# Mamba block: delta and u computed on GpSimd instead of VectorE, and the tile loops written out

**Trace summary.** One profiled execution on the slowest core, in us unless ns is written; L12 is line 12 of the kernel. 1 busy time (PEld: TensorE's weight loads), 2 busy tenths in 40 slices (PEclk: granted clock), 3 DMA queues, 4 the chain that ended last, 5 costly groups with the idle time before them and its releaser, 6 DMA issues. The chain is left out here.

```text
span 3371.5 us, 56768 instructions
## 1 busy us (share of the span) xinstructions
PE 2990.9 (89%) x17184; PEld 2371.4 (70%) x17184; DVE 2767.8 (82%) x3864; ACT 2038.3 (60%) x3310; POOL 1692.5 (50%) x1813
## 2 busy tenths in 40 slices
PE   6888997897897888888889756999999999999998
PEld 3667676666676766666767644888787878787886
DVE  2999999999999998999999965677777777676765
ACT  5877876776786786787777633444444444444443
POOL 2565565465466456556546531444444444444444
PEclk8999998998999999999999987999999999999999
DMA  1223233323232332322332240000000000000000
GB/s 42 54 61 81 51 70 70 68 65 68 60 65 67 69 63 59 80 56 65 70 63 64 63 130 19 13 20 20 21 20 25 21 21 20 21 20 20 26 13 19
DMA packets 67377, 162.23 MB, mean 48 GB/s; under 512 B 4128, under 2 KB 53536, under 8 KB 54240
## 3 DMA queue, kind: packets, MB, share of 16 engines
q0 software_dynamic: 13824, 100.67, 14.8%
q1 hardware_dynamic: 53216, 57.41, 5.2%
HBM read 40.62 MB, written 16.78 MB: 17 GB/s over the span
## 5 line engine op out<-in xcount | busy, mean ns | idle before, releaser
L614 DVE TENSOR_TENSOR_SCAN stage<-stage,bx_ps 128x512 f32<-128x512 f32 x1024 | 1227.2, 1207 | 102.6 <-PE ht_ps L658 62.5
L658 PE MATMUL ht_ps<-ident,stage 128*128 128x128 f32 x4096 | 658.3, 286 | 183.3 <-DVE y_acc L600 167.1
L334 POOL TENSOR_SCALAR stage<-u_t,bc 128x512 f32<-128x512 f32 x1024 | 708.7, 813 | 136.9 <-PE bx_ps L658 101.1
L658 PEld LDWEIGHTS bx_ps<-ident,stage 128*128 128x128 f32 x4096 | 505.3, 147 | 321.5 <-issue 197.6
L468 ACT ACTIVATE stage<-delta,a_neg 128x512 f32<-128x512 f32 x1024 | 695.5, 717 | 34.8 <-DVE stage L614 29.0
L658 PE MATMUL bx_ps<-ident,stage 128*128 128x128 f32 x4096 | 652.8, 284 | 69.5 <-POOL stage L334 34.6
L1098 POOL TENSOR_TENSOR stage<-stage 128x512 f32<-128x512 f32 x256 | 335.7, 1311 | 744.4 <-DVE stage L1372 433.0
L658 PEld LDWEIGHTS ht_ps<-ident,stage 128*128 128x128 f32 x4096 | 491.4, 147 | 240.6 <-DVE y_acc L600 149.8
L1378 DVE TENSOR_TENSOR f_a_parts<-stage,f_a_parts 128x512 fp32r<-128x512 f32 x256 | 245.5, 959 | 215.9 <-ACT f_a_parts L1179 215.8
L321 POOL DMA_DIRECT2D part_sum<-part x96 | 84.8, 883 | 616.2 <-ACT part L485 571.7
L485 ACT ACTIVATE part<-ht_ps,bc 128x512 f32<-128x512 f32 x384 | 261.8, 682 | 211.8 <-PE ht_ps L658 206.2
(11 more groups left out here) (158 smaller groups left out, 4714.3 us busy)
## 6 DMA issues: line engine op xcount, KB each, us to landing
part_sum<-part POOLq DMA_DIRECT2D x96, 1024.0 KB, 7.1
stage<-x_between SPq DMA_DIRECT2D x32, 512.0 KB, 4.1
xs<-in_x SPq DMA_DIRECT2D x16, 512.0 KB, 3.9
xr<-in_x SPq DMA_DIRECT2D x16, 512.0 KB, 4.0
x_between<-xr SPq DMA_DIRECT2D x16, 512.0 KB, 3.0
out<-stage SPq DMA_DIRECT2D x16, 512.0 KB, 2.9
w_in<-in_w_in SPq DMA_DIRECT2D x1, 1024.0 KB, 6.0
stage<-in_w_gate SPq DMA_DIRECT2D x1, 1024.0 KB, 5.0
```

Source lines behind the costliest of these rows:

```text
L334: nc.gpsimd.tensor_scalar(v[:, n % 2, j], u_t[:, par, j], bc[:, par, j, n:n + 1], 1.0, ALU.mult, ALU.mult).then_inc(v_ready, 1)
L614: nc.vector.tensor_tensor_scan(h[:, n % 2, i], da[:, n % 2, i], bx_ps[i][:, :], 0.0, ALU.mult, ALU.add).then_inc(scan_done, 1)
L658: last = nc.tensor.transpose(out[:, i * P:(i + 1) * P], b, ident[:, :])
```

**Old kernel.**

- time, median of 3 runs: 3368.47 us (3367.58 to 3370.41)
- profiled execution: its time, its span: 3373.41 us, 3371.5 us
- TensorE busy: 2990.9 us (89%)
- VectorE busy: 2767.8 us (82%)
- ScalarE busy: 2038.3 us (60%)
- GpSimd busy: 1692.5 us (50%)
- TensorE busy in 1122 to 1244 us: 108.08 us of 122
- GpSimd additions of the convolution (L296): 192 of them, mean 1170 ns
- GpSimd multiplications for v (L334): 1024 of them, mean 813 ns

**Reference program.**

```python
xz = x @ W_in.T                      # x is layer-normalised
xc, z = split(xz); xc = silu(causal_conv(xc, K=4) + conv_b)
dBC = xc @ W_x.T                     # 64 columns for delta, 16 Bm, 16 Cm
delta = softplus(dBC[..., :64] @ W_dt.T + b_dt)
deltaA = exp(delta[..., None] * A)   # A: 512 channels x 16 states
BX = delta[..., None] * Bm * xc[..., None]
hs = scan over time: h = deltaA * h + BX
y = einsum('bldn,bln->bld', hs, Cm) + Dp * xc
out = y * silu(z) @ W_out.T          # then layernorm and residual
```

**Patch.** Delta and u (unit places 50, 54, 57, 59) go from VectorE's `prep` to GpSimd's, at places 49, 53, 56, 58. One copy of ScalarE and one statistics piece of VectorE get other places. The loops over tiles and over the feed-forward groups are written out in both stages. The tables of which state is summed by which engine are written in another form (`SHARED`, `on_act`, `on_dve`), with the same states as before for each of the four units.

```diff
-PART = (0, 1, 4, 7, 9, 11, 13)
+SHARED = ((0, 1, 4, 7, 9, 11, 13), (0, 1, 4, 7, 9, 11, 13), (0, 1, 4, 7, 9, 11, 13), (0, 1, 4, 7, 9, 11, 13))
...
-def over_tiles(eng, count, step):
+def over_tiles(count, step):
     step(0, 0, 0)
     step(1, 1, 1)
-    with eng.Fori(2, count - 3, 2) as i:
+    for i in range(2, count - 2, 2):
         step(i, 0, None)
         step(i + 1, 1, None)
...
-        SILU, DT_COPY, BC_COPY = (38, 44, 54)
+        SILU, DT_COPY, BC_COPY = (38, 45, 54)
...
-        DELTA = (50, 54, 57, 59)
+        DELTA = (49, 53, 56, 58)
...
-        STATS2 = (39, 44, 49, 50)
+        STATS2 = (42, 44, 49, 50)
...
         # GpSimd, prep(s, par, q)
+                if q in DELTA:
+                    c = DELTA.index(q)
+                    if begun(UNITS * (s - 1)):
+                        pool.wait_ge(da_ready, UNITS * (s - 1))
+                    pool.wait_ge(ln_ready, DC * s + c + 1)
+                    nc.gpsimd.tensor_tensor(delta[:, par, c], sp_relu[:, c], sp_abs[:, c], ALU.add).then_inc(delta_ready, 1)
+                    pool.wait_ge(delta_ready, DC * s + c + 1)
+                    nc.gpsimd.tensor_tensor(u[:, c], delta[:, par, c], xc[:, par, c], ALU.mult).then_inc(u_ready, 1)
...
         # VectorE
-            def prep(s, par, q):
-                if q in DELTA:
-                    c = DELTA.index(q)
-                    if begun(UNITS * (s - 1)):
-                        dve.wait_ge(da_ready, UNITS * (s - 1))
-                    dve.wait_ge(ln_ready, DC * s + c + 1)
-                    nc.vector.tensor_tensor(delta[:, par, c], sp_relu[:, c], sp_abs[:, c], ALU.add).then_inc(delta_ready, 1)
-                    dve.wait_ge(delta_ready, DC * s + c + 1)
-                    nc.vector.tensor_tensor(u[:, c], delta[:, par, c], xc[:, par, c], ALU.mult).then_inc(u_ready, 1)
...
         def over_groups(main):
-            def run(eng):
-                main(0, 0, 0)
-                main(1, 1, 1)
-                with eng.Fori(2, GROUPS - 3, 2) as m:
-                    main(m, 0, None)
-                    main(m + 1, 1, None)
+            main(0, 0, 0)
+            main(1, 1, 1)
+            for m in range(2, GROUPS - 2, 2):
+                main(m, 0, None)
+                main(m + 1, 1, None)
...
```

More of the change, by code:

```diff
@@ L30, with shared, on_act, on_dve @@
 EPS = 1e-5
-PART = (0, 1, 4, 7, 9, 11, 13)
+SHARED = ((0, 1, 4, 7, 9, 11, 13), (0, 1, 4, 7, 9, 11, 13), (0, 1, 4, 7, 9, 11, 13), (0, 1, 4, 7, 9, 11, 13))
+TURNS = len(SHARED[0])
 DIRECT = 1
-WHOLE = tuple(n for n in range(NS) if n not in PART)
-LATER = tuple(n for n in PART if n != DIRECT)
-SUM_AT = {0: 3, 4: 6, 7: 9, 9: 11, 11: 13, 13: 15}
+LATER = tuple(k for k in range(TURNS) if k != DIRECT)
+SUM_AT = (3, 6, 9, 11, 13, 15)
 LAG = 1
-YS, PS, SUMS = DC * len(WHOLE), DC * len(PART), len(LATER)
+YS, PS, SUMS = DC * (NS - TURNS), DC * TURNS, len(LATER)
 LORA_SCALE = 2.0
+def shared(n, i):
+    return n in SHARED[i]
+def on_act(n, i):
+    return sum(shared(*divmod(t, DC)) for t in range(DC * n + i))
+def on_dve(n, i):
+    return DC * n + i - on_act(n, i)
+def turn_done(k):
+    return max(on_act(SHARED[i][k], i) for i in range(DC)) + 1
 def begun(count):
@@ L234, in taken @@
         def taken(m, n, i):
-            if n in PART:
-                return part_ready, PS * m + DC * PART.index(n) + i + 1
-            return y_done, YS * m + DC * WHOLE.index(n) + i + 1
+            if shared(n, i):
+                return part_ready, PS * m + on_act(n, i) + 1
+            return y_done, YS * m + on_dve(n, i) + 1
         def in_bank(s, at):
@@ L270, in main @@
                     sp.dma_start(xr[:, :, :], row(x_v, m - 1)).then_inc(xr_loaded, 16)
-            over_tiles(sp, SEQS, main)
+            over_tiles(SEQS, main)
             sp.wait_ge(ht_done, UNITS * SEQS)
@@ L313, in add_parts @@
             def add_parts(m, n):
-                for k, late in enumerate(LATER):
-                    if SUM_AT[late] == n:
-                        pool.wait_ge(part_ready, PS * m + DC * (PART.index(max(late, DIRECT)) + 1))
+                for k, turn in enumerate(LATER):
+                    if SUM_AT[k] == n:
+                        pool.wait_ge(part_ready, PS * m + turn_done(max(turn, DIRECT)))
                         if begun(SUMS * m + k):
@@ L320, in add_parts @@
                         pass_waits(pool, pool_passed)
-                        nc.gpsimd.dma_start(part_sum[:, :, :], part[:, k % 2], accum_op=ALU.add).then_inc(part_added, 16)
+                        nc.gpsimd.dma_start(part_sum[:, :, :], part[:, (SUMS * m + k) % 2], accum_op=ALU.add).then_inc(part_added, 16)
             def main(m, par, edge):
@@ L355, in _ @@
                 prep(0, 0, q)
-            over_tiles(pool, SEQS, main)
+            over_tiles(SEQS, main)
             add_parts(SEQS - 1, NS)
@@ L474, in scaled @@
                 scale = bc[:, par, i, NS + n:NS + n + 1]
-                if n == DIRECT:
+                turn = SHARED[i].index(n)
+                if turn == DIRECT:
                     to = part_sum[:, i]
@@ L479, in scaled @@
                 else:
-                    k = LATER.index(n)
-                    to = part[:, k % 2, i]
+                    k = LATER.index(turn)
+                    to = part[:, (SUMS * m + k) % 2, i]
                     if begun(SUMS * m + k - 1):
@@ L498, in main @@
                             ms, t = behind(m, DC * n + i)
-                            if t // DC in PART:
+                            if shared(t // DC, t % DC):
                                 scaled(ms, par if DC * n + i >= DC + LAG else 1 - par, t // DC, t % DC)
@@ L523, in _ @@
                 decay(0, 0, 0, i)
-            over_tiles(act, SEQS, main)
+            over_tiles(SEQS, main)
             for t in range(UNITS - DC - LAG, UNITS):
-                if t // DC in PART:
+                if shared(t // DC, t % DC):
                     scaled(SEQS - 1, 1, t // DC, t % DC)
@@ L593, in add @@
                 dve.wait_ge(ht_done, at + 1)
-                if n == WHOLE[0]:
+                before = [k for k in range(n) if not shared(k, i)]
+                if not before:
                     if begun(DC * m):
@@ L598, in add @@
                 else:
-                    dve.wait_ge(y_done, YS * m + DC * (WHOLE.index(n) - 1) + i + 1)
+                    dve.wait_ge(y_done, YS * m + on_dve(before[-1], i) + 1)
                     nc.vector.scalar_tensor_tensor(y_acc[:, i], ht_ps[i % 2][:, :], scale, y_acc[:, i],
@@ L603, in main @@
             def main(m, par, edge):
-                first, last = edge == 0, edge == SEQS - 1
+                first = edge == 0
                 ahead = edge in (None, 0, 1)
@@ L617, in main @@
                             ms, t = behind(m, DC * n + i)
-                            if t // DC in WHOLE:
+                            if not shared(t // DC, t % DC):
                                 add(ms, par if DC * n + i >= DC + LAG else 1 - par, t // DC, t % DC)
@@ L623, in main @@
                             late(m - 2, DC * n + i)
-                        if not last:
-                            prep(m + 1, 1 - par, DC * n + i)
                         if ahead:
@@ L634, in _ @@
             for q in range(PIECES):
-                prep(0, 0, q)
-            for q in range(PIECES):
                 norm(1, q)
             dve.wait_ge(bc_ready, 1)
-            over_tiles(dve, SEQS, main)
+            over_tiles(SEQS, main)
             for t in range(UNITS - DC - LAG, UNITS):
-                if t // DC in WHOLE:
+                if not shared(t // DC, t % DC):
                     add(SEQS - 1, 1, t // DC, t % DC)
@@ L782, in _ @@
                 prep(0, 0, q)
-            over_tiles(pe, SEQS, main)
+            over_tiles(SEQS, main)
             for t in range(UNITS - DC - LAG, UNITS):
@@ L1045, in over_groups @@
         def over_groups(main):
-            def run(eng):
-                main(0, 0, 0)
-                main(1, 1, 1)
-                with eng.Fori(2, GROUPS - 3, 2) as m:
-                    main(m, 0, None)
-                    main(m + 1, 1, None)
[L1052 to L1055, removed]
+            main(0, 0, 0)
[3 more added lines that the diff above has]
+                main(m + 1, 1, None)
+            main(GROUPS - 2, 0, GROUPS - 2)
+            main(GROUPS - 1, 1, GROUPS - 1)
+            main(GROUPS, 0, GROUPS)
         def on(edge):
@@ L1079, in main @@
                     sp.dma_start(row(out_v, m - 1), o[:, :, :]).then_inc(y_stored, 16)
-            over_groups(main)(sp)
+            over_groups(main)
             sp.wait_ge(y_stored, 16 * GROUPS)
@@ L1104, in main @@
                         nc.gpsimd.tensor_tensor(o[:, :, :], o[:, :, :], xr[:, :, :], ALU.add).then_inc(y_ready, 1)
-            over_groups(main)(pool)
+            over_groups(main)
         @block.scalar
@@ L1221, in _ @@
             silu_of(0, 0, 0)
-            over_groups(main)(act)
+            over_groups(main)
         @block.vector
```

(4 more changed lines are left out.)

**Effect.** Change in run time: -2.4%.

| | before | after |
|---|---|---|
| time, median (4 runs each) | 3369.44 us | 3289.52 us |
| ratio, 95% interval | | 0.9763 (0.9746 to 0.978) |
| profiled execution: its span | 3371.5 us | 3287.7 us |
| start of the feed-forward weights' conversion on ScalarE (end of the Mamba stage) | 2019.9 us | 1948.4 us |
| from there to the end | 1351.6 us | 1339.3 us |

What follows compares the result with a forecast made beforehand. The prediction took VectorE to bound the Mamba tile and TensorE the feed-forward loop. From 3368 us it took 90 for the move, 33 for the Mamba loop and 2 for the feed-forward loop: 3243 us, range 3185 to 3325.

Steps and rivals of the forecast that it cites:

- VectorE limits the Mamba tile, and the long addition is a wait for GpSimd: Middle Mamba tile: VectorE busy about 113 of 122 us; a 4.89 us delta addition is held up by eight GpSimd multiplications.
- 145 us leave VectorE: Mamba stage: delta and u, 6.9 + 2.8 = 9.7 us a tile, leave VectorE; 145 us over 15 tiles.
- 3.7 us a tile come back as waits, net 90 us: Mamba tiles: waits for v and TensorE's work take back part of 9.7 us, leaving net 6 us a tile, 90 in 15.
- late v: Mamba tile: GpSimd, waiting in order for ScalarE's logarithms, delivers products v late two or three times a tile; 3 us.
- 0.7 us of TensorE: Mamba tile: TensorE, busy about 105 of 122 us, leaves little room and takes another 0.7 us.
- 33 us in the Mamba stage: Mamba loop turns: TensorE stands 7.2 us for issue, the scan behind it 6.5 us, five times; writing out saves 33 us.
- 2 us in the feed-forward stage: Feed-forward loop turns: no gap of note on TensorE, which bounds that loop; writing it out saves 2 us.
- the two other small pieces moved: ScalarE's copy and VectorE's statistics piece at other places: claimed to bring nothing.
- The way to the other side: Mamba tiles: v late four times by 3 us, 35 us more, and issue stalls cancelling the 33; about 3403 us; slower 0.08.

**Why the prediction was right in direction, and where a term was off.**

**The main cause of the outcome.** The kernel went from 3369.4 to 3289.5 us, 80 us, for two reasons of the same size. Writing the loops out is worth 40 us: alone it gave 3330.8 us. Moving delta and u from VectorE to GpSimd is worth the other 41 us on top of that, because VectorE, the busiest engine of the Mamba stage, has less to do: 134.4 us less in the stage, of which 93.4 us come back as idle time, and the stage ends 41.0 us earlier (1989.4 and 1948.4 us). The largest single part of what VectorE is rid of was a wait: one addition a tile had stood 4.8 us behind a row of eight GpSimd multiplications. With delta and u left on VectorE and only that addition placed two units earlier, ahead of the row, the kernel took 3267.0 us, 64 us below the loops alone. So removing the wait is enough for the whole gain of the move, and the changed kernel is 22 us slower than it need be.

**VectorE limits the Mamba tile, and the long addition is a wait for GpSimd (right).** The prediction read one addition of 4.89 us as VectorE held up by GpSimd on its way to SBUF, the memory that both read. Cut to 16 of 512 columns, the addition still lasted 4.28 us and ended within 0.03 us of GpSimd's row, while its three neighbours fell to about 0.15 us. The Trainium skill, in "SBUF — State Buffer", section "Who interferes with whom", says that a VectorE instruction with two SBUF inputs contends with a GpSimd instruction that reads SBUF; by that rule the addition waits, and the traces agree (4.80 us where 0.66 is usual). The Trainium skill, in "SBUF — State Buffer", section "SBUF: two separate sides", says that whichever of the two starts first keeps the shared pair of ports for the whole instruction while the other blocks. Here the wait went beyond one instruction of 0.7 us: it lasted to the end of a row of eight.

**145 us leave VectorE (right by its records).** With the loops written out in both, VectorE's additions and multiplications of 100.5 and 44.3 us went, 144.8 us. Its records overlap a little, so that its busy time in the Mamba stage fell by 134.4 us.

**3.7 us a tile come back as waits, net 90 us (the step that failed: a mis-sized term).** The prediction forecast 90 us from the move and it brought 41 (35 with the loops kept), less than half. VectorE's idle time before its scans rose by 90 us against the loops alone, from 75.4 to 165.5 us: 6 us for each of 15 tiles, where 3 us of late v and 0.7 us of TensorE had been set down. The late v itself was sized well: TensorE's waits for GpSimd's products, between 223 and 1880 us, rose from 24.2 us (45 waits) to 75.1 us (71), which is 51 us where 3.7 us a tile make 55. What was not foreseen is that VectorE stands longer than that once it is relieved, mostly until TensorE has transposed states back (23.0 us of its idle time with the loops alone, 100.2 us in the changed kernel). Some of that may still be late v, since TensorE does its work in one fixed order; it was not told apart.

VectorE's time in the Mamba stage shows where the rest went, all with the loops written out:

| | VectorE busy | VectorE idle | end of the stage |
|---|---|---|---|
| delta and u on VectorE | 1824.0 us | 165.4 us | 1989.4 us |
| the same, one addition placed ahead of GpSimd's row | 1768.3 us | 170.8 us | 1939.1 us |
| delta and u on VectorE at the old places, cut to 16 columns | 1772.8 us | 177.6 us | 1950.4 us |
| delta and u on GpSimd (the changed kernel) | 1689.6 us | 258.8 us | 1948.4 us |
| delta and u on GpSimd, cut to 16 columns | 1689.4 us | 232.7 us | 1922.1 us |

As long as delta and u stay on VectorE, what it is spared is nearly all gained: 50.3 of 55.7 us for the wait, 39.0 of 51.2 us for the plain work. With both on GpSimd 134.4 us are spared and 41.0 gained. The length of GpSimd's eight operations explains about 20 us of what is given back: cut to 16 columns they left 3269.8 us instead of 3289.5.

**The rest of what is given back is open.** With delta and u computed by nobody and ScalarE reporting them the kernel took 3292.9 us, more than with the short operations, and VectorE stood 169.5 us before its scans. GpSimd waited 10.5 us there for its accumulating DMA before it made v; but the kernel with the one addition placed earlier has a wait of 10.2 us at that place too and took 3267.0 us, so this order alone does not explain it. Whether ScalarE's added waits do was not tried. That GpSimd stands in order for the logarithms, the prediction's reason for late v, is not shown as a cause: with no logarithm to wait for TensorE still waited 52.3 us for v, exactly as long as with the short operations.

**TensorE's clock was left out of the prediction.** The same 10880 matmuls of the Mamba stage kept TensorE busy for 1692.7 us with the loops alone, 1662.6 us in the changed kernel, 1654.9 us with the short operations and 1681.0 us where nobody computes delta and u; the mean granted clocks of the four kernels were 0.960, 0.972, 0.976 and 0.964. With the loops alone the clock fell to 0.50 behind a stand of TensorE of 4.11 us, and this stand followed the long addition. So in this tile the wait of VectorE also made TensorE slower for some microseconds. What that is worth was not tested. It is not needed for the gain of placing the one addition earlier, where VectorE's 55.7 us less of work cover the 50.3 us that the trace shows. It may be part of why the kernel in which nobody computes delta and u is slow: TensorE was busy 26 us longer there than with the short operations, and the Mamba stage ended 30 us later.

**The loops: 33 us in the Mamba stage (right, 30.5), 2 us in the feed-forward stage (too small, 11.0).** The first was read from the 7.2 us stand of TensorE at a turn, with 6.5 us of the scan behind it, times five. With the loops alone written out the Mamba stage ended 30.5 us earlier and what follows took 11.0 us less. For the second only TensorE's own gaps were looked at; the trace before had ScalarE standing 22.6 us and TensorE 7.6 us at the five turns of that loop, and both went.

**The sum.** 3243 us was forecast, with 3185 to 3325 as the range; 3289.5 lies in it, 46 us above: 49 us too much for the move (on top of the loops), 2.5 too much for the first loop, less 9 too little for the second, make 42.5 of the 46; the rest is within the spread of the single runs. That the second loop was put too low and so made up for some of the move's error is luck. That the two other small pieces moved bring nothing was not tested by itself.

**The way to the other side** was v late by 3 us four times a tile and stalls on issue in the written-out code. The latter did not come: the longest stand for issue in 530 to 590 us fell to 0.3 us. The former came to about a third in the tile looked at: three waits of 1 to 1.8 us.

**What to carry to other kernels.**

When one record of a short operation is several times as long as its siblings, look at what another engine runs at that moment; if both end together, try a place earlier in the order before moving the work away. Here one changed number was worth 64 us, and moving eight operations to a slower engine 41. What is taken from the busiest engine can come back as waits when it goes to an engine that feeds it: here 50 of 56 us where the work stayed on it, 41 of 134 where the work went to the engine that makes v. Run the kernel with the operation shortened to almost nothing on each of the two engines to see first what the move can bring. For a loop, count the stands at its turns on every engine, not only on the busiest.

**What the runs showed of the hardware that was not expected.**

- VectorE's two-input addition waited for the end of a whole row of eight GpSimd instructions, 4.28 us for 16 columns, though each of them is only 0.7 us long; a sum with one input in PSUM ran in 0.73 us within such a row.
- The same addition and multiplication of 128x512 f32 take 0.67 and 0.69 us on VectorE, 1.27 and 1.30 us on GpSimd; cut to 16 columns 0.14 and 0.17 us on VectorE, 0.22 us on GpSimd.
- Behind a stand of TensorE of 4.11 us the granted clock was 0.50, its lower level of 1.2 GHz, from 1006 to 1010 us, and four matmuls took 1.08 us instead of 0.60.
- A turn of the loop cost TensorE 7.2 us with nothing to wait for that the profile shows in the Mamba stage, and at most 1.8 us in the feed-forward stage, where ScalarE stood up to 4.7 us.
